# A macaron block on one core: the opening phase rearranged

**Profile.** The page is one execution under the profiler, slowest core; times in us unless marked ns, Lnnn a source line. Parts: engine busy times, 40 slices in busy tenths (PEclk is TensorE's granted clock), DMA queues, the critical chain, the costliest instruction groups (busy, mean ns, idle before and its releaser), DMA issues.

```text
span 280.2 us, 5209 instructions
## 1 busy us (share of the span) xinstructions
PE 239.4 (85%) x1431; PEld 181.1 (65%) x1431; DVE 224.5 (80%) x566; ACT 183.7 (66%) x417; POOL 209.1 (75%) x280
## 2 busy tenths in 40 slices
PE   0028689999999899999999999978699899899995
PEld 0014457776877678877877667864377567667684
DVE  1986999999999967536867987568999898988884
ACT  2546686777867565765577987964748658756562
POOL 6687888978879997625658699636787988996682
PEclk9999999999999999999999999999889999999999
DMA  6900000000000000000000000000000110110103
GB/s 149 255 1 0 1 2 2 0 1 0 0 0 2 0 1 2 0 0 4 1 2 1 1 2 0 2 1 1 0 0 4 37 37 2 40 37 2 37 0 112
DMA packets 7422, 5.21 MB, mean 19 GB/s; under 512 B 294, under 2 KB 6630, under 8 KB 7398
## 3 DMA queue, kind: packets, MB, share of 16 engines
q1 hardware_dynamic: 7398, 4.93, 6.4%
HBM read 2.83 MB, written 2.10 MB: 18 GB/s over the span
## 4 chain that ended last, share of the span: by engine, by line
PE 34%; POOL 21%; DVE 17%; issue 17%; ACT 6%; POOLq 0%; DVEq 0%; ACTq 0%
PE b_d L1239 8%; PE b_g L1190 4%; PE b_s L1280 4%; POOL hq L500 4%; PE b_u L1198 4%; PE b_g L1306 3%; DVE hid L901 3%; POOL x_sum L469 2%; POOL xq L474 2%; PE b_g L1214 2%; POOL h_v L481 2%; DVE h_ngrid L952 2%; DVE ffn_norm_stats L870 2%; PE b_d L1235 2%; POOL late_xq L474 2%
## 5 line engine op out<-in xcount | busy, mean ns | idle before, releaser
L1190 PE MATMUL b_g<-wguT,xqT 128*128 128x352 f32 x128 | 46.2, 483 | 8.4 <-ACT hqT L682 4.5
L1239 PE MATMUL b_d<-wdT,hqT 128*128 128x128 f32 x372 | 50.5, 277 | 0.8 <-ACT hqT L682 0.7
L481 POOL TENSOR_TENSOR h_v<-hid,h_inv 128x704 f32<-128x704 f32 x31 | 43.0, 1387 | 10.6 <-DVE h_inv L923 10.3
L500 POOL TENSOR_TENSOR hq<-h_ngrid,h_nscale 128x352 f32<-128x352 f32 x63 | 48.7, 793 | 2.7 <-DVE h_ngrid L952 2.3
L1239 PEld LDWEIGHTS b_d<-wdT,hqT 128*128 128x128 f32 x372 | 45.8, 191 | 3.7 <-ACT hqT L682 0.8
L1198 PE MATMUL b_u<-wguT,xqT 128*128 128x352 f32 x128 | 46.1, 484 | 0.8 <-DVE hid L901 0.7
L682 ACT ACTIVATE hqT<-b_g 128x384 f32<-128x384 f32 x64 | 27.8, 488 | 13.4 <-PE b_g L1214 13.4
L1190 PEld LDWEIGHTS b_g<-wguT,xqT 128*128 128x128 f32 x128 | 22.4, 193 | 21.2 <-ACT hqT L682 7.3
L901 DVE TENSOR_TENSOR hid<-sg,b_u 128x704 f32<-128x704 f32 x32 | 27.7, 867 | 7.8 <-PE b_u L1198 6.7
L1198 PEld LDWEIGHTS b_u<-wguT,xqT 128*128 128x128 f32 x128 | 24.1, 198 | 14.7 <-DVE hid L901 3.3
L614 ACT ACTIVATE xn<-resid,ffn_norm_nmean_rstd,ffn_norm_rstd 128x128 f32<-128x128 f32 (+1 forms) x64 | 27.0, 487 | 8.4 <-POOL ffn_norm_nmean_rstd L447 8.4
(11 more groups left out here) (120 smaller groups left out, 479.2 us busy)
## 6 DMA issues: line engine op xcount, KB each, us to landing
out<-resid SPq DMA_DIRECT2D x7, 256.0 KB, 2.3
resid<-L_attn_x SPq DMA_DIRECT2D x2, 256.0 KB, 4.4
w_gate_raw<-L_ffn_w_gate SPq DMA_DIRECT2D x1, 176.0 KB
w_up_raw<-L_ffn_w_up SPq DMA_DIRECT2D x1, 176.0 KB
w_down_raw<-L_ffn_w_down SPq DMA_DIRECT2D x1, 176.0 KB, 6.1
out<-resid SPq DMA_DIRECT2D x1, 128.0 KB, 1.9
out<-resid SPq DMA_DIRECT2D x2, 64.0 KB, 1.6
qkv_raw<-L_attn_W_q SPq DMA_DIRECT2D x1, 64.0 KB, 8.5
```

The source lines that it names most:

```text
L481: g.tensor_tensor(h_v4[:, j, :].rearrange("p (n k) -> p n k", k=BLOCK), hid[:, j, :, :].rearrange("p t (n k) -> p (t n) k", k=BLOCK), h_in ...
L500: g.tensor_tensor(hq[:, j, t, 0:F].rearrange("p (n k) -> p n k", k=BLOCK), h_ngrid[:, j, t * F:(t + 1) * F].rearrange("p (n k) -> p n k", ...
L1190: last = t_.matmul(b_g[:, t, 0:F], xqT[:, par, c * P:(c + 1) * P], wguT[:, 0, :], start=True, stop=True)
L1239: last = t_.matmul(at, hqT[0:r, t, c * P:(c + 1) * P], wdT[0:r, c, :], start=not start and not before_last and c == 0, stop=(c == FC - 1))
```

**Starting point.**

| what | before |
|---|---|
| time, median of 3 runs | 281.46 us (281.3 to 282.88) |
| the profiled execution: its time, its span | 282.55 us, 280.2 us |
| PE busy | 239.4 us (85%) |
| DVE busy | 224.5 us (80%) |
| POOL busy | 209.1 us (75%) |
| ACT busy | 183.7 us (66%) |
| loads and stores | 5.21 MB, 19 GB/s over the span |

**Reference program.**

```python
def fp4_quant_dequant(x):            # blocks of 16 along the last dimension
    xb = x.reshape(shape[:-1] + (shape[-1] // 16, 16))
    scale = jnp.maximum(jnp.max(jnp.abs(xb), axis=-1, keepdims=True) / 6.0, 1e-12)
    idx = jnp.searchsorted(_MID, jnp.abs(xb / scale))
    q = _GRID[idx] * jnp.sign(xb) * scale
    return q.reshape(shape)

def fp4_linear(x, w):
    return jnp.einsum('bsk,nk->bsn', fp4_quant_dequant(x), fp4_quant_dequant(w))

def ffn(x):                          # w_gate, w_up: 352 x 128; w_down: 128 x 352
    h = jax.nn.silu(fp4_linear(x, w_gate)) * fp4_linear(x, w_up)
    return fp4_linear(h, w_down)

x = x + 0.5 * ffn(layernorm(x))
x = x + attention(layernorm(x))      # softmax(causal(q k^T / sqrt(128))) v
x = x + 0.5 * ffn(layernorm(x))
```

**Patch.** The order of the entries ahead of the loop is changed, and a feed-forward step is cut in four parts where it had three (what was part 2 is now parts 2 and 3; part 2 holds VectorE's and GpSimd's share, part 3 ScalarE's and TensorE's, and of step 0 also ScalarE's `h_scales` moves into part 2). The weights' quantising is split in `largest` (largest values and scales) and `inverse`. The squares of the weights go to PSUM instead of SBUF. The rows of sequences 0 and 1 use the form that the loop uses (`x_square_in_bank`, `x_add_square`, `x_take_square`) instead of a square in SBUF, a rounding number made by ScalarE and an addition by GpSimd. The zero fills are gone, and `w_gate` and `w_up` are worked on in 88 partitions. `w_gate`, `W_q`, `W_k`, `w_down` and `W_v` are issued by ScalarE. `w_down` is quantised behind the first gate product. TensorE makes ten products that nothing reads. The first gate product waits for one weight copy and the first up product for two. Sequence 1 is one whole step with the rows of sequences 2 and 3 beside it. The diff, cut to its core:

```diff
+    AWAKE = 10
...
+        def w_sq(m):
+            return b_u[:, m, :] if m < 2 else b_d
+
+        def w_rows(m):
+            return WR if m < 2 else P
...
             first_rows(0, "statistics")
-            weights("quantise", 0)
+            weights("largest", 0)
+            weights("inverse", 0)
             first_rows(0, "normalise")
             weights("quotient", 0)
-            first_rows(1, "statistics")
+            weights("largest", 1)
             first_rows(0, "scales")
             weights("square", 0)
-            weights("quantise", 1)
+            weights("inverse", 1)
             weights("round", 0)
+            weights("qk turn")
+            weights("keep awake")
             weights("quotient", 1)
-            first_rows(0, "rounding")
+            first_rows(0, "square")
             weights("rescale", 0)
             weights("square", 1)
             first_rows(0, "grid")
+            weights("qk copy")
             weights("turn", 0)
-            first_rows(1, "normalise")
             weights("copy", 0)
             weights("round", 1)
+            weights("qk product")
             first_rows(0, "transpose")
-            weights("quantise", 2)
             weights("rescale", 1)
-            weights("quotient", 2)
+            weights("qk product copy")
+            first_rows(1, "statistics")
             weights("turn", 1)
             weights("copy", 1)
-            first_rows(1, "scales")
+            first(0, 0, False, (0,))
+            weights("largest", 2)
+            weights("inverse", 2)
+            first_rows(1, "normalise")
+            weights("quotient", 2)
             first_rows(2, "statistics")
             weights("square", 2)
+            first(0, 0, False, (1,))
+            first_rows(2, "normalise")
+            first_rows(1, "scales")
+            first(0, 0, False, (2,))
+            first_rows(1, "square")
+            first_rows(1, "grid")
             weights("round", 2)
-            first_rows(1, "rounding")
-            first_rows(2, "normalise")
-            first_rows(1, "grid")
-            first(0, 0, False, (0,))
             weights("rescale", 2)
-            first_rows(2, "scales")
-            first(0, 0, False, (1,))
+            first(0, 0, False, (3,))
             weights("turn", 2)
             weights("copy", 2)
-            first(0, 0, False, (2,))
-            first_rows(3, "statistics")
-            weights("qk")
-            first_rows(2, "rounding")
-            weights("qk product")
-            first(1, 1, False, (0,))
-            first_rows(3, "normalise")
-            first(1, 1, False, (1,))
-            first_rows(2, "grid")
-            first(1, 1, False, (2,))
+            first(1, 1)
             loop(eng, first, 2, B - 3, 2)
...
             sp.dma_start(resid[:, 0:T, :], x_v[:, 0:T, :]).then_inc(s_x0, 16)
-            sp.wait_ge(s_wzero, 2)
-            sp.dma_start(w_raw[0][0:WR, :].rearrange("p (c k) -> p c k", c=WC),
-                         w_gate.rearrange("(c p) k -> p c k", p=WR)).then_inc(s_w[0], 16)
             sp.dma_start(w_raw[1][0:WR, :].rearrange("p (c k) -> p c k", c=WC),
                          w_up.rearrange("(c p) k -> p c k", p=WR)).then_inc(s_w[1], 16)
             sp.dma_start(resid[:, T:2 * T, :], x_v[:, T:2 * T, :]).then_inc(s_x1, 16)
-            sp.dma_start(w_raw[2][:, :], w_down).then_inc(s_w[2], 16)
             sp.dma_start(resid[:, 2 * T:, :], x_v[:, 2 * T:, :]).then_inc(s_x2, 16)
-            for n, w in enumerate((W_q, W_k, W_v)):
-                sp.dma_start(qkv_raw[:, n, :], w).then_inc(s_wqkv, 16)
...
-            g.memset(w_raw[0][:, :], 0.0).then_inc(s_wzero, 1)
-            g.memset(w_raw[1][:, :], 0.0).then_inc(s_wzero, 1)
...
-                    if stage == "statistics":
+                    if stage == "normalise":
                         inv_std(ffn_norm, m, m == 0)
                     elif stage == "scales":
+                        pool.wait_ge(s_xsum, m)
                         x_quotient(m, m % 2)
-                    elif stage == "rounding":
-                        x_add_magic(m)
...
+            s.dma_start(w_raw[0][0:WR, :].rearrange("p (c k) -> p c k", c=WC),
+                        w_gate.rearrange("(c p) k -> p c k", p=WR)).then_inc(s_w[0], 16)
+            for n, w in enumerate((W_q, W_k)):
+                s.dma_start(qkv_raw[:, n, :], w).then_inc(s_wqkv, 16)
             act.wait_ge(s_const, 1)
             load_table(ACT.Silu)
+            s.dma_start(w_raw[2][:, :], w_down).then_inc(s_w[2], 16)
+            s.dma_start(qkv_raw[:, 2, :], W_v).then_inc(s_wvalue, 16)
...
                 act.wait_ge(s_wv, m + 1)
-                n = F if m == 2 else WC * D
-                s.activation(w_sq[:, m, 0:n], w_v4[:, m, 0:n], ACT.Square, scale=ROUND_SQUARE ** 0.5).then_inc(s_wsq, 1)
+                if m == 2:
+                    act.wait_ge(s_qkc, 1)
+                n, r = F if m == 2 else WC * D, w_rows(m)
+                s.activation(w_sq(m)[0:r, 0:n], w_v4[0:r, m, 0:n], ACT.Square,
+                             scale=ROUND_SQUARE ** 0.5).then_inc(s_wsq, 1)
 
...
-                        if seq(k):
-                            h_scales(2 * g, 0, start and k == 0)
+                        if seq(k) and not (start and k == 0):
+                            h_scales(2 * g, 0, False)
...
+                    if 2 in parts and start and k == 0:
+                        h_scales(2 * g, 0, True)
+                    if 3 in parts:
...
-                    elif stage == "rounding":
+                    elif stage == "square":
                         x_scales(m)
-                        x_square(m)
-                        x_round_number(m, m + 1)
...
-                        x_take_magic(m)
+                        x_add_square(m)
+                        dve.wait_ge(s_xsum, m + 1)
+                        x_take_square(m)
...
-                elif piece == "qk":
-                    pe.wait_ge(s_wqkv, 48)
+                elif piece == "keep awake":
+
+                    pe.wait_ge(s_xinv, 1)
+                    for _ in range(AWAKE):
+                        t_.matmul(b_g[:, 1, 0:P], ident[:, :], ident[:, :], start=True, stop=True)
+                elif piece == "qk turn":
+                    pe.wait_ge(s_wqkv, 32)
                     for m in range(2):
...
-                    pe.wait_ge(s_wcopy, 2)
+                    pe.wait_ge(s_wcopy, 1)
...
-                if not start:
+                if start:
+                    pe.wait_ge(s_wcopy, 2)
+                else:
                     pe.wait_ge(s_h, n)
...
             def h_transpose(n, j, start, after_gate, last_pair=False):
-                if start:
-                    pe.wait_ge(s_wcopy, 4)
                 if after_gate:
...
                     if j == 0 and t == 0 and isinstance(g, int) and g == 0:
-                        pe.wait_ge(s_qkc, 1)
+                        pe.wait_ge(s_wcopy, 4)
...
-                    if 2 in parts:
+                    if 3 in parts:
                         if seq(k + 1) and (start or k > 0):
                             x_transpose(g + 1, early_rows((k + 1) % 2) if start else late_rows(b + 1), False)
                         if pair(2 * k - 2):
...
+                            if k == -1:
+                                pe.wait_ge(s_wvalue, 16)
```

More of the change, by code:

```diff
@@ L135, in macaron_kernel @@
         s_w = [sem("w_gate_loaded"), sem("w_up_loaded"), sem("w_down_loaded")]
-        s_wqkv = sem("wqkv_loaded")
+        s_wqkv = sem("w_q_and_w_k_loaded")
+        s_wvalue = sem("w_v_loaded")
         s_const = sem("constants_made")
         s_table = sem("tables_loaded")
-        s_wzero = sem("w_raw_zeroed")
         s_wmath = sem("w_math")
@@ L309, in run_layers @@
             attend(-2, -2, (0, 1, 2))
-            first(B - 2, B - 2, True, (1, 2))
+            first(B - 2, B - 2, True, (1, 2, 3))
             attend(-2, -2, (3,))
@@ L316, in run_layers @@
             attend(-1, -1, (2,))
-            first(B - 1, B - 1, True, (2,))
+            first(B - 1, B - 1, True, (2, 3))
             first(B, B, True, (0, 1))
             attend(-1, -1, (3,))
-            first(B, B, True, (2,))
+            first(B, B, True, (2, 3))
             first(B + 1, B + 1, True, (0,))
@@ L325, in run_layers @@
             attend(1, 1, (0, 1, 2))
-            first(B + 1, B + 1, True, (2,))
+            first(B + 1, B + 1, True, (2, 3))
             attend(1, 1, (3,))
@@ L339, in run_layers @@
             attend(B, B, (3,))
-            last(0, 0, False, (1, 2))
+            last(0, 0, False, (1, 2, 3))
             steps(last, 1, B + 1)
@@ L510, in ffn, with step @@
             def ffn(base):
-                def step(b, k, new_rows=True, parts=(0, 1, 2)):
+                def step(b, k, new_rows=True, parts=(0, 1, 2, 3)):
                     g = base + b
@@ L662, in h_square @@
                 if bank == "weights":
-                    act.wait_ge(s_wcopy, 4)
```

(36 more changed lines are left out.)

30 lines of the change are left out of this document (14 added, 16 removed).

**Outcome.** The edit hardly moved the run time (-0.4%).

The changed kernel takes 280.93 us (median of 22 runs, 279.99 to 281.79), the kernel before 282.0 us (22 runs, 281.16 to 283.34). The ratio is 0.996 with a 95% interval of 0.9947 to 0.9973, so the gain is 0.8 to 1.5 us. The profiled executions took 279.99 us (span 278.1 us) after and 282.55 us (span 280.2 us) before. The spans of all 22 executions after have a median of 279.1 us, so the trace shown here is one of the quicker ones and its 2.1 us overstates the gain.

A forecast was written before the change was run, and what follows sets the result against it. The quantising chain through VectorE, ScalarE and GpSimd in program order was taken to bound the first 35 us; 6.5 us gained, part given back in the second sequence, then an unchanged 11.2 us period: 281.5 - 6 = 275.5 us, range 272.8 to 278.8.

The forecast's parts named there:

- Step 1: Before the first gate product: shorter quantising chain and earlier w_gate bring it near 16 instead of 22.57 us, 6.5 us earlier.
- Step 2: First to second gate product: second sequence's rows, now prepared after the first gate, take 10.4 us (26.4 instead of 34.42 us).
- Step 3: Second to third gate product: a regular step of 10.8 to 11.2 us, formerly 9.0; third gate near 37.4 us.
- Step 4: Opening phase on TensorE: the dummy products fill idle time and were counted as nothing.
- The other side: Opening loads: a ScalarE issue meeting a full queue lasts 5.92 us, delays the first rows' normalising, ends near 283 us.

**Why the prediction was wrong.**

**What was foreseen.** 275.5 us, 6 us faster, with a range of 272.8 to 278.8 us. The kernel took 280.93 us where the kernel before took 282.0 us. The forecast placed the gate products of the first three sequences at 16, 26.4 and 37.4 us and let the rest follow. They came at 17.11, 29.59 and 41.67 us. What failed are the two intervals behind the first gate product: 10.4 us were counted and 12.48 us measured, then 11.0 us counted and 12.08 us measured, together 3.2 of the 4.3 us by which the third gate product missed. That the rest follows the third gate product with a period of 11.2 us was right.

**The main cause.** The first gate product did come 5.46 us earlier, but it does not end the opening phase; the third does, and it came only 1.75 us earlier. The change mostly moved work from in front of the first gate product to behind it. In front, VectorE's busy time fell from 15.00 to 10.95 us; from there to the third it rose from 17.55 to 20.65 us. Over both it fell by 0.95 us. The additions that were taken from GpSimd went to VectorE; GpSimd had 6.2 us less work up to the third gate product, and the third did not follow. The stretch from the first to the third gate product grew by 3.71 us: VectorE is busy for 3.10 us more of it and not busy for 0.61 us more.

Most of the growth, 3.08 us, lies between the second and the third gate product, where VectorE is nearly always busy: 8.52 of 9.00 us before 11.10 of 12.08 us after, and 11.56 of 11.70 us once TensorE's clock is kept up. With 0.71 us less rounding of w_down just ahead of the second gate product and off the path to it (TensorE's clock kept up), that interval became 0.39 us shorter; the rest went into a wait for ScalarE. Between the first and the second gate product VectorE is busy for only 9.55 of 12.48 us, and up to 25.12 us the chain of waits runs through ScalarE and GpSimd, which normalise the next rows. So the moved work is the cause by what the traces add up to and by one run that varies a part of it. No run put the work back in front of the first gate product, and its full price is not shown.

**Step 1, the first gate product near 16 us, 6.5 us earlier.** Nearly right: 17.11 us. The removed addition and the steps out of PSUM did what was said (VectorE's steps take 0.69 us; the first xq starts at 14.33 instead of 17.89 us). What was missed is the start: the first statistics begin at 4.77 us where they began at 3.71 us. In the six traces with this order of loads, in which ScalarE issues w_gate, W_q and W_k beside the first rows, they begin at 4.68 to 5.50 us. Once ScalarE's loads wait for the first rows they begin at 3.73 us in one trace and at 4.36 us in another. So ScalarE's loads beside the first rows are the likely cause; its size varies from one execution to the next. The Trainium skill says in "DMA: Bandwidth & Descriptors", section "Issuing engines are not separate DMA queues", that loads issued by different engines run on the same 16 DMA engines and interleave, so that a second issuer saves only the time of issuing. The traces agree: the first load takes 4.00 us in the changed kernel and 2.95 us where ScalarE's loads wait for it.

**Step 2, 10.4 us from the first to the second gate product.** This is the term that was most mis-sized: 12.48 us. Most of the second sequence's rows' preparation now lies behind the first gate product, on one chain through all engines in program order, and two things stand in it that the forecast did not see. ScalarE normalises the third sequence's rows (1.65 us) before it squares the second's, whose input is ready at 23.63 us, so VectorE waits 1.52 us; with the normalising moved behind the square (TensorE's clock kept up) that wait was 0.69 us, and the third gate product came 0.76 us sooner behind the first. And TensorE, idle for 5.61 us meanwhile, comes back at a lower clock. With both mended the interval was still 11.61 us, with VectorE busy for 9.52 us of it. So about 1.2 us above the forecast stay open; up to 0.4 us of them may be the products that kept the clock up, which held the second sequence's transposes.

**Step 3, 10.8 to 11.2 us for the second sequence's step.** It took 12.08 us. Between the first and the third gate product the granted clock is 0.86 in the mean, and the second sequence's first gate products take 2.21 us where they take 1.35 us in the loop. With 24 more products in the idle time the granted clock stayed at 1.00 and the stretch from the first to the third gate product fell from 24.56 to 23.71 us, so the clock's share of both intervals is 0.85 us, 0.47 us in the first and 0.38 us in this one. What remained was 11.70 us with VectorE busy for 11.56 us. With the normalising moved as well the step took 11.34 us, close to the forecast: its regular length was right, and what lengthened it is the clock and VectorE's work left over from the interval before.

**Step 4, nothing for the dummy products.** This left out a help, the ten products that nothing reads ahead of the first gate product: without them the kernel took 281.86 us and was level with the kernel before (ratio 0.9999, 0.9977 to 1.0021), and the third gate product came 1.3 us later, counted from the first statistics. The Trainium skill describes in "TensorE: Matmul & The Clock Gate", Part 1, a clock that is at half rate when the engine has been idle and is released by activity. The runs agree: the dummy products make the first gate products quick (1.38 us, and 2.18 us without them), and products in the idle time keep the granted clock at 1.00 where it fell to 0.74 and 0.77.

**The other side, 283 us because an issue on ScalarE lasts as long as the 5.92 us that W_q's took on SyncE.** It did not come about: ScalarE's issues take 0.36 to 0.64 us each.

**The sum.** The third gate product was forecast at 37.4 us and came at 41.67 us, 4.3 us later. The first load accounts for 1.06 us of it, the clock for 0.85 us, the wait behind ScalarE's normalising for 0.76 us; the remaining 1.6 us (1.2 us between the first and the second gate product, 0.3 us between the second and the third) no run took apart. Between the gain of this pair of traces (2.1 us of span) and that of the medians (1.1 us) lies the spread of single executions: the first load's landing alone varies by 0.8 us among the traces of this order. How it varies in the kernel before is not known from its one trace.

**What to carry to other kernels.**

Measure an opening phase at the point from which both kernels keep the same pace, not at the first product of interest, and add up the busiest engine's work up to that point: what merely moved behind the first product can come back. The sum bounds only the stretches in which that engine is nearly always busy; elsewhere follow the chain of waits. When work is moved away from an engine, ask whether the engine that receives it is the one that is busy. An engine left idle for some microseconds in the middle of a ramp can cost again when it returns, and a load put beside the first one can delay the first.

**What the runs showed of the hardware.**

- The granted clock in the profile does not show that TensorE starts at the lower of its two levels. In the kernel before it reads 1.00 in every window up to 42 us, yet the first two gate products of 352 columns (a row marked x4) take 2.69 us and the two at 34.42 us take 1.35 us, which is the ratio of the levels, 1.2 and 2.4 GHz. Go by the duration of a known product. In the changed kernel the fall after the idle time does show (0.74 from 21 to 28 us).
- Three VectorE steps with both tensors in SBUF took 1.42, 1.43 and 1.53 us in the kernel before, each begun while GpSimd was at work on a step of its own; the step like the last of them takes 0.69 us at 27.22 us, where GpSimd is idle. Where VectorE began first, its step took 0.63 and 0.68 us, and the GpSimd step that began beside it took 1.38 and 1.44 instead of 1.06 us. With the squares in PSUM, the steps that answer to the three take 0.69 us, also beside GpSimd. The Trainium skill speaks in "VectorE: DVE Perf Modes", section "Two Vector instructions with no wait between them", of a second SBUF read interface that VectorE shares with GpSimd; the rows fit that, and no run here took it apart.
- A small load issued late behind a large one is slow: W_k, 64 KB, took 7.82 us when ScalarE issued it at 4.15 us, behind W_q on its queue and beside the load of the other rows. Issued by SyncE at 2.65 us, ahead of that load, it took 4.5 us.
